# A graph network on one core: 98 target gathers moved ahead, node base in halves, chunks finished in their own turn, row chunks loaded ahead

## The chip, the cores and the metric

The kernel runs on one core of a Trainium2 chip. The metric is the device time of one execution in microseconds, the median of three runs. The engines are named as in the profile: PE (TensorE matmul), PEld (its weight load), DVE (VectorE), ACT (ScalarE), POOL (GpSimd) and SP (SyncE, which only issues DMAs here). A letter q behind a name (SPq, ACTq, POOLq) is the engine's own instruction queue.

## The reference, cut to what matters

There are N = 100000 nodes with 16 features and E = 50000 edges (src, dst), sorted by dst. Four graph layers run one after the other, each on a normalized copy of x and added to it:

```python
h = relu(layernorm(x)); x = x + L0(h, edge_attr_16, ..., src, dst)   # softmax over the edges of a target
h = relu(layernorm(x)); x = x + L1(h, src, dst, edge_weight)         # message summed at src
h = relu(layernorm(x)); x = x + L2(h, edge_attr_8, ..., edge_index)  # 16x16 matrix of each edge times h[src]
h = relu(layernorm(x)); x = x + L3(h, edge_index, ...)               # three GCN layers, then three dense layers
```

Every layer reads rows of a node table at src or dst and sums rows at dst (L1 at src), so there is one gather of 128 rows for each 128 edges again and again.

## The kernel before

The edges are padded to 392 columns of 128 (ET = 392), the nodes to 784 columns (NT = 784). A gather or scatter of one column is one `indirect_dma_start` on POOL. The program is a row of stages with a barrier of all engines between two (`core.end_stage`). A column for an edge chunk comes 14 at a time (G = 14, EC = 28 chunks), for a node chunk also 14 at a time (56 chunks).

- **setup** (lines 262 to 378): loads indices, fills table `a0` with zeros, computes where a target's run of edges starts and ends. POOL does nothing.
- **features** (381 to 443): 14 chunks of the nodes; DVE computes layernorm and relu in operations of 896 elements, the result goes to table `xh`. POOL does nothing.
- **attention** (446 to 755, layer L0): 98 chunks of C = 4 columns. POOL issues for each chunk 4 gathers of targets (line 570, x at dst, needed only in the next stage and so written back to table `xd` by SP), 4 scatters of the chunk two before (line 579) and 4 gathers of sources for the chunk two ahead (line 561). DVE begins a chunk with the multiplication of line 727 and reaches line 746 when ACT has taken the exponentials of line 657; ACT spreads the next chunk's sources (line 647) ahead of these exponentials. At the start of the stage POOL issues the sources of chunks 0 and 1 and then enters the loop.
- **message_sum** (758 to 975, layer L1): POOL gathers and scatters with addition. The change doesn't touch it.
- **edge_layer** (978 to 1117, layer L2): 28 chunks. POOL gathers 14 columns (line 1026). DVE's `prepare` does the layernorm of a chunk (from line 1085 on), `messages` multiplies and reduces the products of PE's projections (lines 1105 and 1107) and ends with a scan (line 116). The order of DVE is prepare(1), messages(0), prepare(2), messages(1) and so on. PE transposes h of a chunk first (line 1055) and projects its edge attributes in 7 groups after it (line 1063), in three PSUM buffers.
- **gcn_first** (1120 to 1228) and **gcn_next** with W = 16 and W = 32 (1270 to 1400): 28 chunks each, gathers at line 1257. gcn_next does `aggregate` of chunk c+1 (lines 1372 and 1374) ahead of `finish` of chunk c (line 1383, then the scan). ACT places the indices of chunk c+2 (line 1265) after the copy of chunk c's transposed rows.
- **NodeBase** (1403 to 1491) runs inside gcn_first and gcn_next with W = 16, once for two edge chunks, over 28 node columns: DVE does layernorm, polynomial, a second layernorm (`vector`, after the even chunk), PE transposes and multiplies (lines 1446 and 1451), DVE adds (`finish`, line 1491, after the odd chunk). ACT (`scalar`) and PE (`tensor`) take their parts at the even chunk.
- Behind the last chunk of such a layer, `lanes.vector` computes what one partition hands to the next, and POOL adds it to the table (line 142) once all rows are stored.
- **node_gcn** (1494 to 1853): POOL brings the edge sums into table `f`: for each of 28 chunks four DMAs load rows from the tables t2, t3a, t3b and t3c (line 1604, three chunks before the first scatter, then one chunk after each), 14 scatters write them (line 1615), and `scattered(e - 1)` after them (lines 1607 and 1608) tells SP, by the semaphore `landed`, that chunk e - 1 is in the table. SP loads a node chunk of f (line 1592) when the edge chunks that it needs have landed; DVE begins it at line 1840; PE, ACT and DVE run a pipeline of 56 node chunks.

Of the kernel before, what the change touches and what calls it, by code (L numbers as in the profile page):

```python
# [16 lines left out]
ALU = mybir.AluOpType  # L17
# [6 lines left out]
P = 128  # L24
# [11 lines left out]
FW = D + D + 2 * D + 4 * D  # L36
FAR = 1 << 20
# [224 lines left out]
def setup(core, io, d, lanes, m):  # L262
# [20 lines left out]
    pen_in, cnt_in, rows_out, cnt_back = sem("pen_in"), sem("cnt_in"), sem("rows_out"), sem("cnt_back")  # L283
    window = lambda k: io["dst_ext"][k:k + EP].rearrange("(p t) -> p t", p=P)
# [96 lines left out]
def features(core, io, d):  # L381
# [8 lines left out]
    inv_in, x_read, x_copied, var_in, root_in, row_in, own = (sem(f"ft_{n}") for n in ("inv_in", "x_read", "x_copied", "var_in", "root_in", "row_in", "own"))  # L390
    blk = lambda ap: ap.rearrange("(p t) w -> p t w", p=P)
    LOOP = NT // GN // 2
    with ctx, nc.Block() as block:
        @block.sync
# [51 lines left out]
def attention(core, io, d, m):  # L446
# [24 lines left out]
    xd_idx, xd_rows = sb("att_xdi", [P, 2, C], I32), sb("att_xdr", [P, 2, C, D])  # L471
# [10 lines left out]
    ratio_in, out_in, rows_in, endi_in = one("ratio_in", "out_in", "rows_in", "endi_in")  # L482
    at_b = io["dst_ext"][1:1 + EP].rearrange("(p t) -> p t", p=P)
# [22 lines left out]
    with ctx, nc.Block() as block:  # L506
        @block.sync
        def _(sp):
# [19 lines left out]
            def keep_targets(c, i, k):  # L528
                sp.wait_ge(xd_got[k], (i + 1) * (C * DMA))
                sp.dma_start(xd[:, cols(c * C, C), :], xd_rows[:, k]).then_inc(xd_kept[k], DMA)  # L530
# [23 lines left out]
        def _(pool):  # L554
# [10 lines left out]
            def gather_targets(c, i, k):  # L565
# [3 lines left out]
                for t in range(C):  # L569
# [23 lines left out]
            scatter(NCH - 1, LOOP - 1, 1)  # L593
            for k in range(2):
# [375 lines left out]
def edge_layer(core, io, d, m, lanes, base):  # L970
# [26 lines left out]
    with ctx, nc.Block() as block:  # L997
# [973 lines left out]
```

## Time and profile before

| what | value |
|---|---|
| median of 3 runs | 6147.85 us (6147.02 to 6151.58) |
| the profiled execution | 6147.27 us, of which 6145.5 us are the span |
| busy: POOL, DVE | 4454.5 us (72%), 3960.9 us (64%) |
| busy: PE, ACT | 2895.6 us (47%), 1407.9 us (23%) |
| granted TensorE clock | 1.000 over the span |
| an f load of one node chunk (896 KB, SP) | 5.9 us from issue to landing |

Nine stages follow one another: setup to 32.5 us, features to 132.4, attention to 1841.3, message_sum to 3132.8, edge_layer to 3681.7, gcn_first to 4220.1, gcn_next W = 16 to 4827.2, gcn_next W = 32 to 5390.0, node_gcn to 6145.5. Busy time of POOL leaves out what the page calls issue, some 0.3 us ahead of each gather, so an engine that waits for nobody shows less than 100%.

### The profile page before, as it was taken

How to read it: one execution, taken by the hardware profiler on the slowest of the kernel's cores; microseconds unless marked ns; L12 is line 12 of the kernel's file. 1: busy time of each engine (PE TensorE's matmuls, PEld its weight loads, DVE VectorE, ACT ScalarE, POOL GpSimd, SP SyncE). 2: the span in 40 equal slices, each digit the busy share in tenths (PEclk: the TensorE clock that was granted, in tenths of full speed). 3: DMA queues.
4: the chain of work that ended last, by engine and by line, in shares of the span. 5: the costliest groups of instructions: out<-in, count | busy, mean ns of one | idle time of the engine just before them, and what ended most of it. 6: DMA issues, size and time to landing. Idle time of an engine off the chain costs nothing. (4 is left out here: it accounts for less than half of the span.)

```text
span 6145.5 us, 56550 instructions
## 1 busy us (share of the span) xinstructions
PE 2895.6 (47%) x11892; PEld 1751.6 (29%) x11892; DVE 3960.9 (64%) x7151; ACT 1407.9 (23%) x3210; POOL 4454.5 (72%) x4040
## 2 busy tenths in 40 slices
PE   0777777777761010101037770001322344449998
PEld 0444444444430010101025550000111222224444
DVE  7999998999887555555547765553444222348886
ACT  1444444444430000000000000000111111125555
POOL 0777777777777888888867757776777577678883
PEclk9999999999999999999999999999999999999999
DMA  5222222222222222222210002222222222255552
GB/s 218 70 54 54 54 54 54 54 54 54 54 45 56 36 28 36 28 36 28 28 10 16 17 19 28 31 31 32 36 30 35 29 36 36 35 138 146 165 148 86
DMA packets 443729, 337.73 MB, mean 55 GB/s; under 512 B 291023, under 2 KB 397760, under 8 KB 443038
## 3 DMA queue, kind: packets, MB, share of 16 engines
q0 software_dynamic: 178432, 81.58, 13.1%
q1 hardware_dynamic: 211192, 232.33, 12.0%
q10 hardware_dynamic: 54054, 23.29, 1.3%
q14 instruction: 37, 0.30, 0.0%
q8 instruction: 14, 0.23, 0.0%
HBM read 190.56 MB, written 152.56 MB: 56 GB/s over the span
## 5 line engine op out<-in xcount | busy, mean ns | idle before, releaser
L614 PE MATMUL p_w<-att_ef,att_w 17*128 17x512 f32 x784 | 704.2, 1075 | 199.7 <-DMA att_ef<-in_ef_t 123.4
L830 POOL DMA_INDIRECT l_nodes<-ms_total,ms_to x392 | 615.9, 1571 | 133.2 <-issue 121.5
L561 POOL DMA_INDIRECT att_xsr<-x_and_h,att_xsi x392 | 450.1, 1148 | 265.9 <-DMA att_xsi<-in_src_s 147.0
L861 PE MATMUL p_ms<-one_only,ms_same_before 128*128 128x49 bf16 x392 | 85.5, 218 | 1072.3 <-DVE ms_same_before L950 1072.3
L570 POOL DMA_INDIRECT att_xdr<-in_x,att_xdi x392 | 448.3, 1144 | 119.5 <-issue 118.9
L1257 POOL DMA_INDIRECT g_rows<-t3a_rows,g_idx x392 | 400.2, 1021 | 173.2 <-issue 121.0
L579 POOL DMA_INDIRECT att_nodes<-att_rows,att_end x392 | 420.2, 1072 | 131.6 <-issue 120.1
L1615 POOL DMA_INDIRECT final_nodes<-fs_rows,end_f x392 | 419.8, 1071 | 119.5 <-issue 119.5
L1257 POOL DMA_INDIRECT g_rows<-t3b_rows,g_idx x392 | 402.2, 1026 | 135.8 <-issue 125.4
L815 POOL DMA_INDIRECT ms_a<-att_nodes,ms_idx x392 | 400.3, 1021 | 138.2 <-issue 104.5
L1257 POOL DMA_INDIRECT gf_rows<-t_rows,gf_idx x392 | 390.2, 995 | 133.7 <-issue 124.7
L1026 POOL DMA_INDIRECT el_rows<-l_nodes,el_idx x392 | 378.1, 965 | 138.8 <-issue 123.9
L1372 DVE TENSOR_TENSOR g_a<-g_rows,y 128x224 f32<-128x224 f32 (+1 forms) x56 | 40.7, 726 | 646.6 <-DMA g_rows<-t3b_rows,g_idx 379.8
L1063 PE MATMUL p_el_w<-el_edge_w,el_ea 9*128 9x256 f32 x784 | 354.5, 640 | 111.1 <-DVE el_prod L1105 111.1
L614 PEld LDWEIGHTS p_w<-att_ef,att_w 17*128 17x128 f32 x784 | 243.6, 325 | 518.6 <-issue 324.1
L605 PE MATMUL p_hb<-ident,att_hs 128*128 128x128 f32 x784 | 218.6, 435 | 345.8 <-ACT att_hs L647 208.9
L861 PEld LDWEIGHTS p_ms<-one_only,ms_same_before 128*128 128x128 bf16 x392 | 46.3, 118 | 1079.8 <-DVE ms_same_before L950 1079.8
L623 PEld LDWEIGHTS p_att_out<-att_sel,att_ratio 128*128 128x128 f32 x1568 | 346.5, 333 | 13.3 <-issue 9.5
L623 PE MATMUL p_att_out<-att_sel,att_ratio 128*128 128x16 f32 x1568 | 336.9, 365 | 13.1 <-DVE att_ratio L708 13.1
L1063 PEld LDWEIGHTS p_el_w<-el_edge_w,el_ea 9*128 9x128 f32 x784 | 250.9, 328 | 204.1 <-DVE el_prod L1105 130.5
L647 ACT COPY att_hs<-att_xsr 128x256 f32<-128x256 f32 x392 | 129.3, 400 | 780.8 <-DMA att_xsr<-x_and_h,att_xsi 779.3
L605 PEld LDWEIGHTS p_hb<-ident,att_hs 128*128 128x128 f32 x784 | 140.3, 217 | 537.1 <-ACT att_hs L647 236.5
(336 smaller groups left out, 7973.3 us busy)
## 6 DMA issues: line engine op xcount, KB each, us to landing
final_nodes<-att_zeros SPq DMA_DIRECT2D x98, 512.0 KB, 2.7
ng_f<-final_nodes SPq DMA_DIRECT2D x56, 896.0 KB, 5.9
ms_srow<-in_src_rows SPq DMA_DIRECT2D x28, 896.0 KB
x_and_h<-ft_row ACTq DMA_DIRECT2D x14, 896.0 KB, 3.6
att_pen<-pen_row SPq DMA_DIRECT2D x98, 128.0 KB, 3.3
t3c_rows<-g_row SPq DMA_DIRECT2D x28, 448.0 KB
fs_rows<-t3c_rows POOLq DMA_DIRECT2D x28, 448.0 KB
ft_x<-in_x SPq DMA_DIRECT2D x14, 448.0 KB
```

Source lines behind the costliest of these rows:

```text
L561: nc.gpsimd.indirect_dma_start(out=xs_rows[:, k, t, :], out_offset=None, in_=d["xh"][:, :], in_offset=bass.IndirectOffsetOnAxis(ap=xs_idx[ ...
L570: nc.gpsimd.indirect_dma_start(out=xd_rows[:, k, t, :], out_offset=None, in_=io["x"][:, :], in_offset=bass.IndirectOffsetOnAxis(ap=xd_idx[ ...
L579: nc.gpsimd.indirect_dma_start(out=d["a0"][:, :], out_offset=bass.IndirectOffsetOnAxis(ap=end_idx[:, k, t:t + 1], axis=0), in_=rows[:, k, ...
L605: mm = nc.tensor.transpose(p_hb[:, t * P:(t + 1) * P], hs[:, k, t, u * P:(u + 1) * P], m["ident"][:])
L614: mm = nc.tensor.matmul(p_w[u][:, q, :], weights[:, (2 * q + u) * P:(2 * q + u + 1) * P], ef[:, k, :], start=True, stop=True)
L623: mm = nc.tensor.matmul(p_out[:, t, :], ratio[:, u, t * P:(t + 1) * P], sel[:], start=(u == 0), stop=(u == 1))
L815: nc.gpsimd.indirect_dma_start(out=a0r[:, k, t, :], out_offset=None, in_=d["a0"][:, :], in_offset=bass.IndirectOffsetOnAxis(ap=idx[:, k, t ...
L830: nc.gpsimd.indirect_dma_start(out=d["a1"][:, :], out_offset=bass.IndirectOffsetOnAxis(ap=to_idx[:, g, t:t + 1], axis=0), in_=total[:, g, ...
L1026: nc.gpsimd.indirect_dma_start(out=rows[:, k, t, :], out_offset=None, in_=d["a1"][:, :], in_offset=bass.IndirectOffsetOnAxis(ap=idx[:, k, ...
L1063: mm = nc.tensor.matmul(p_w[(k * NW + q) % 3][:, j * D * D:(j + 1) * D * D], ea[:, k, 2 * q + j, :], edge_w[:], start=True, stop=True)
L1257: nc.gpsimd.indirect_dma_start(out=rows[:, k, t, :], out_offset=None, in_=table[:, :], in_offset=bass.IndirectOffsetOnAxis(ap=idx[:, k, t: ...
L1615: nc.gpsimd.indirect_dma_start(out=d["f"][:, :], out_offset=bass.IndirectOffsetOnAxis(ap=m["end_f"][:, e * G + t:e * G + t + 1], axis=0), ...
```

## The change

- Of the 392 target gathers, 98 are taken out of the attention loop: 20 are issued by POOL in setup, 56 in features and 22 at the start of attention, behind the sources of chunks 0 and 1; each of the three groups ends with a wait for its own DMAs. Their rows stay in SBUF and POOL writes them to `xd` with one DMA. The loop gathers 3 target columns a chunk instead of 4.
- NodeBase's DVE work is cut in two: `vector` after the even chunk, the second layernorm (`second`) after the odd one, `finish` one turn later, behind the last chunk for the last block. PE's part moves to the odd chunk, ACT's is divided.
- edge_layer does prepare(c), messages(c) in one turn; PE projects three groups before it waits for h and transposes. gcn_next does aggregate(c), finish(c) in one turn.
- node_gcn: SP loads the rows of the first four edge chunks before its constants; POOL loads from chunk 4 on; POOL waits for the scatters of chunk 0 directly behind them.

```diff
+XC = 4
+XT = 3
+EARLY = ET - ET // XC * XT
+EARLY_SETUP = 20
+EARLY_FEATURES = 76
...
+def gather_early_targets(nc, pool, io, early, first, last, idx_in, idx_seen, got):
+
+    pool.wait_ge(idx_in, idx_seen)
+    for t in range(first, last):
+        nc.gpsimd.indirect_dma_start(
+            out=early["rows"][:, t, :], out_offset=None, in_=io["x"][:, :],
+            in_offset=bass.IndirectOffsetOnAxis(ap=early["idx"][:, t:t + 1], axis=0)).then_inc(got, DMA)
+    pool.wait_ge(got, (last - first) * DMA)
...
+        @block.gpsimd
+        def _(pool):
+            gather_early_targets(nc, pool, io, early, 0, EARLY_SETUP, targets_in, DMA, targets_got)
+
         @block.sync
         def _(sp):
+            sp.dma_start(early["idx"][:], window(1)[:, 0:EARLY]).then_inc(targets_in, DMA)
             for dst, src in loads:
                 sp.dma_start(dst, src).then_inc(loaded, DMA)
...
+        @block.gpsimd
+        def _(pool):
+            pool.sem_inc(targets_told, 1)
+            gather_early_targets(nc, pool, io, early, EARLY_SETUP, EARLY_FEATURES, targets_told, 1, targets_got)
...
             def loads(c, i, k):
-                since(sp, xd_got[k], i * (C * DMA))
-                sp.dma_start(xd_idx[:, k, :], at_b[:, cols(c * C, C)]).then_inc(xdi_in[k], DMA)
+                since(sp, xd_got[k], i * (XT * DMA))
+                sp.dma_start(xd_idx[:, k, :], at_b[:, cols(EARLY + c * XT, XT)]).then_inc(xdi_in[k], DMA)
...
-                for t in range(C):
+                for t in range(XT):
                     nc.gpsimd.indirect_dma_start(
                         out=xd_rows[:, k, t, :], out_offset=None, in_=io["x"][:, :],
...
             gather_sources(0, 0, 0)
             gather_sources(1, 0, 1)
+            pool.sem_inc(early_told, 1)
+            gather_early_targets(nc, pool, io, early, EARLY_FEATURES, EARLY, early_told, 1, early_got)
+            pool.dma_start(xd[:, 0:EARLY, :], early["rows"][:]).then_inc(early_kept, DMA)
...
-                    pe.wait_ge(h_in, c + 1)
-                    for q in range(2):
-                        mm = nc.tensor.transpose(p_turn[:, q, :], h[:, k, q * TG:(q + 1) * TG, :].rearrange("p t w -> p (t w)"), m["ident"][:])
-                    mm.then_inc(turn_in, 1)
                     pe.wait_ge(ea_in[k], (i + 1) * DMA)
                     for q in range(NW):
                         n = c * NW + q
+                        if q == 3:
+                            pe.wait_ge(h_in, c + 1)
+                            for g in range(2):
+                                mm = nc.tensor.transpose(p_turn[:, g, :], h[:, k, g * TG:(g + 1) * TG, :].rearrange("p t w -> p (t w)"), m["ident"][:])
+                            mm.then_inc(turn_in, 1)
...
-            prepare(0, 0, 0)
-            for i, final in passes(v, LOOP, last_apart=True):
-                prepare(i, 1, 2 * i + 1)
-                messages(i, 0, 2 * i)
-                if not final:
-                    prepare(i + 1, 0, 2 * i + 2)
-                messages(i, 1, 2 * i + 1)
+            for i, _ in passes(v, LOOP):
+                for k in range(2):
+                    prepare(i, k, 2 * i + k)
+                    messages(i, k, 2 * i + k)
...
                     if k == 0:
-                        node.scalar(act, i)
+                        node.scalar(act, i, 0, 2)
+                    else:
+                        node.scalar(act, i, 2, 3)
+                        node.scalar_turned(act, i)
...
                     if k == 0:
+                        if not is_first(i):
+                            node.finish(v, i - 1)
                         node.vector(v, node_st, i)
                     else:
-                        node.finish(v, i)
+                        node.second(v, node_st, i)
                 st.end_pass()
+            node.finish(v, LOOP - 1)
...
-                    if node and k == 0:
+                    if node and k == 1:
                         node.tensor(pe, i, m["ident"][:])
...
-            aggregate(0, 0, 0)
-            for i, last in passes(v, LOOP, last_apart=True):
-                aggregate(i, 1, 2 * i + 1)
+            for i, _ in passes(v, LOOP):
+                aggregate(i, 0, 2 * i)
+                if node and not is_first(i):
+                    node.finish(v, i - 1)
                 finish(i, 0, 2 * i)
                 if node:
                     node.vector(v, node_st, i)
-                if not last:
-                    aggregate(i + 1, 0, 2 * i + 2)
+                aggregate(i, 1, 2 * i + 1)
                 finish(i, 1, 2 * i + 1)
                 if node:
-                    node.finish(v, i)
+                    node.second(v, node_st, i)
+            if node:
+                node.finish(v, LOOP - 1)
...
+            for e in range(NB):
+                for src, a, w in parts:
+                    sp.dma_start(rows[:, e, :, a:a + w], src[:, e]).then_inc(row_ahead[e], DMA)
             for dst, name in loads:
                 sp.dma_start(dst[:], io[name]).then_inc(consts, DMA)
...
-            for e in range(NB - 1):
-                load_rows(e)
             for e in range(EC):
-                pool.wait_ge(row_in[e % NB], (e // NB + 1) * (4 * DMA))
+                if e < NB:
+                    pool.wait_ge(row_ahead[e], 4 * DMA)
+                else:
+                    pool.wait_ge(row_in[e % NB], e // NB * (4 * DMA))
...
-                if e:
+                if e == 0:
+                    scattered(0)
+                elif e > 1:
                     scattered(e - 1)
-                if e + NB - 1 < EC:
+                if e and e + NB - 1 < EC:
                     load_rows(e + NB - 1)
```

## Rows read from the trace of the kernel before

**Rows 1.** Windows: length, busy us of PE PEld DVE ACT POOL, clock, DMA, GB/s.

```profile
0.00:32.50 32.50, 2.59 (x10) 1.59 (x10) 17.09 (x30) 0.00 (x0) 0.20 (x4) 1.00 0.71 283
32.50:132.40 99.90, 0.00 (x0) 0.00 (x0) 85.75 (x98) 17.93 (x31) 0.00 (x0) 1.00 0.52 193
132.40:1841.30 1708.90, 1239.04 (x3136) 728.81 (x3136) 1535.75 (x1771) 707.80 (x1667) 1318.59 (x1176) 1.00 0.24 57
...
5390.00:6145.50 755.50, 628.84 (x3472) 336.64 (x3472) 544.43 (x1347) 383.71 (x784) 542.41 (x504) 1.00 0.49 138
```

**Rows 2.** The same view, 400 us inside attention.

```profile
200.00:600.00 400.00, 301.92 (x765) 177.58 (x764) 372.46 (x431) 172.36 (x406) 314.58 (x280) 1.00 0.24 54
```

**Rows 3.** Waits, 400 to 1400 us: who waited for whom, total us, times, longest.

```profile
ACT att_hs L647 <- DMA att_xsr<-x_and_h,att_xsi: 493.0, 58, 10.4
...
DVE att_part L746 <- ACT att_ex L657: 62.2, 44, 3.1
```

**Rows 4.** Timeline (start, duration), DVE: start of chunks 3, 11, 97.

```profile
204.57 1.23 DVE L727 TENSOR_TENSOR att_mxv<-p_w,att_hb 128x1024 f32<-128x1024 f32 x1 [0.20 <-DVE att_num L751]
...
332.56 1.22 DVE L727 TENSOR_TENSOR att_mxv<-p_w,att_hb 128x1024 f32<-128x1024 f32 x1 [0.20 <-DVE att_num L751]
...
1807.92 1.23 DVE L727 TENSOR_TENSOR att_mxv<-p_w,att_hb 128x1024 f32<-128x1024 f32 x1
```

**Rows 5.** Timeline, start of attention: POOL's sources of chunks 1 and 2, DVE.

```profile
143.97 0.94 POOL L561 DMA_INDIRECT att_xsr<-x_and_h,att_xsi  x1 [0.31 <-issue]
...
162.38 0.94 POOL L561 DMA_INDIRECT att_xsr<-x_and_h,att_xsi  x1 [12.48 <-DMA att_xsi<-in_src_s]
...
182.45 0.72 DVE L746 TENSOR_TENSOR att_part<-att_mxv,att_ex 128x512 f32<-128x512 f32 x1
```

**Rows 6.** Timeline of attention: a long POOL operation beside one of DVE.

```profile
803.33 1.22 DVE L740 TENSOR_TENSOR att_arg<-att_mxv,att_top 128x1024 f32<-128x1024 f32 x1
803.40 1.97 POOL L570 DMA_INDIRECT att_xdr<-in_x,att_xdi  x1 [0.30 <-issue]
```

**Rows 7.** Timeline of features: one of its long operations.

```profile
99.64 1.09 DVE L163 SCALAR_TENSOR_TENSOR ft_xc<-ft_s,ft_x 128x896 f32<-128x896 f32 x1
```

**Rows 8.** Timeline, end of edge_layer: last rows landed, scan of chunk 26, of 27.

```profile
3641.86 0.39 DVE L1085 TENSOR_TENSOR el_x<-base,el_rows 128x224 f32<-128x224 f32 x1 [3.40 <-DMA el_rows<-l_nodes,el_idx]
...
3655.05 0.66 DVE L116 TENSOR_TENSOR_SCAN el_sums<-el_mask,el_sums 128x240 f32<-128x240 f32 x1
...
3668.85 0.66 DVE L116 TENSOR_TENSOR_SCAN el_sums<-el_mask,el_sums 128x240 f32<-128x240 f32 x1
```

**Rows 9.** POOL's groups: busy us, mean ns, idle before, releasers.

```profile
L1257 POOL DMA_INDIRECT g_rows<-t3a_rows,g_idx x392 | 400.2, 1021 | 173.2 <-issue 121.0 <-ACT g_idx L1265 42.9 <-DVEq L1366 9.4
...
L1604 POOL DMA_DIRECT2D fs_rows<-t_rows x28 | 31.7, 1131 | 7.7 <-DVE ng_tu L1797 7.7
```

**Rows 10.** Timeline, end of gcn_next W = 16: last rows landed, POOL's addition.

```profile
4788.18 0.53 DVE L1372 TENSOR_TENSOR g_a<-g_rows,y 128x224 f32<-128x224 f32 x1 [13.24 <-DMA g_rows<-t3a_rows,g_idx]
...
4818.44 1.61 POOL L142 DMA_INDIRECT t3b_rows<-lane_carry,head_row  x1 [32.03 <-DMA t3b_rows<-g_row]
```

**Rows 11.** Timeline, end of gcn_first: second layernorm, last chunk, product, addition.

```profile
4198.73 0.62 DVE L161 TENSOR_REDUCE gf_nb_s<-gf_nb_x 128x28 f32<-128x448 f32 x1
...
4202.98 0.39 DVE L1214 TENSOR_TENSOR gf_x<-base,gf_rows 128x224 f32<-128x224 f32 x1 [0.16 <-DVE gf_nb_h L1484]
...
4204.65 2.05 PE L1451 MATMUL gf_nb_p_lin<-gf_nb_root_w,gf_nb_turned 113*128 113x112 f32 x8 [0.68 <-ACT gf_nb_turned L1439]
...
4211.32 1.60 POOL L142 DMA_INDIRECT t3a_rows<-lane_carry,head_row  x1 [13.13 <-DMA t3a_rows<-gf_row]
```

**Rows 12.** Timeline of node_gcn: the first scatter and the first of chunk 1.

```profile
5407.27 1.03 POOL L1615 DMA_INDIRECT final_nodes<-fs_rows,end_f  x1 [0.30 <-issue]
...
5429.60 1.02 POOL L1615 DMA_INDIRECT final_nodes<-fs_rows,end_f  x1 [0.30 <-issue]
```

**Rows 13.** Waits from 5405 us to the end.

```profile
DVE node_base L1840 <- DMA ng_f<-final_nodes: 58.2, 3, 45.7
```

More of the change, by code:

```diff
@@ L259, in stage, with setup @@
     return ctx, sb, ps
-def setup(core, io, d, lanes, m):
+def gather_early_targets(nc, pool, io, early, first, last, idx_in, idx_seen, got):
[5 more added lines that the diff above has]
+    pool.wait_ge(got, (last - first) * DMA)
+def setup(core, io, d, lanes, m, early):
     nc, sem = core.nc, core.sem
@@ L378, in _, with features @@
             st.wait()
-def features(core, io, d):
+def features(core, io, d, early):
     nc, sem = core.nc, core.sem
@@ L443, in _, with attention @@
             finish(LOOP - 1, 1)
-def attention(core, io, d, m):
+def attention(core, io, d, m, early):
     nc, sem = core.nc, core.sem
@@ L482, in attention @@
     ratio_in, out_in, rows_in, endi_in = one("ratio_in", "out_in", "rows_in", "endi_in")
+    early_told, early_got, early_kept = one("early_told", "early_got", "early_kept")
     at_b = io["dst_ext"][1:1 + EP].rearrange("(p t) -> p t", p=P)
@@ L593, in _ @@
             scatter(NCH - 1, LOOP - 1, 1)
+            pool.wait_ge(early_kept, DMA)
             for k in range(2):
@@ L1332, in _ @@
                     if node and k == 0:
-                        node.scalar(act, i)
+                        node.scalar(act, i, 0, 2)
+                    elif node:
+                        node.scalar(act, i, 2, 3)
+                        node.scalar_turned(act, i)
             runs.place(act, EC - 1, LOOP - 1, 1)
@@ L1430, in load, with scalar, scalar_turned @@
             sp.dma_start(dst[:].rearrange("p (c j) w -> p c j w", j=G), rows[:, at, :, :]).then_inc(self.rows_in, DMA)
-    def scalar(self, act, i):
+    def scalar(self, act, i, first, last):
+        for r in range(first, last):
+            act.wait_ge(self.var_in, 3 * i + r + 1)
+            self.nc.scalar.activation(self.root[:, r], self.var[:, r], ACT.Sqrt).then_inc(self.root_in, 1)
+    def scalar_turned(self, act, i):
         if is_first(i):
             act.wait_ge(self.ones_in, 1)
-        for r in range(3):
-            act.wait_ge(self.var_in, 3 * i + r + 1)
-            self.nc.scalar.activation(self.root[:, r], self.var[:, r], ACT.Sqrt).then_inc(self.root_in, 1)
         act.wait_ge(self.turn_in, i + 1)
@@ L1478, in vector, with second @@
         tt(self.x2[:], self.x2[:], self.t3[:], ALU.add).then_inc(self.used, 1)
+    def second(self, v, st, i):
+        nc = self.nc
         v.wait_ge(self.used, i + 1)
@@ L1483, in vector @@
         st.wait()
-        stt(self.h2[:], self.xc[:], 0.0, over(self.rs[:], D), ALU.max, ALU.mult).then_inc(self.h_in, 1)
+        nc.vector.scalar_tensor_tensor(self.h2[:], self.xc[:], 0.0, over(self.rs[:], D), ALU.max, ALU.mult).then_inc(self.h_in, 1)
         v.wait_ge(self.h_in, i + 1)
@@ L1571, in node_gcn @@
     rows, row_in, sent, landed = sb("fs_rows", [P, NB, G, FW]), [sem(f"fs_row_in{k}") for k in range(NB)], [sem(f"fs_sent{k}") for k in range(NB)], sem("fs_landed")
+    row_ahead = [sem(f"fs_row_ahead{k}") for k in range(NB)]
     parts, start = [], 0
@@ L1875, in gnn @@
         lanes = Lanes(nc, sb, m["ident"])
-        setup(core, io, d, lanes, m)
-        core.end_stage()
-        features(core, io, d)
-        core.end_stage()
-        attention(core, io, d, m)
-        core.end_stage()
+        with ExitStack() as begin:
+            early = dict(rows=sb("early_rows", [P, EARLY, D], ctx=begin), idx=sb("early_idx", [P, EARLY], I32, ctx=begin))
+            setup(core, io, d, lanes, m, early)
+            core.end_stage()
+            features(core, io, d, early)
+            core.end_stage()
+            attention(core, io, d, m, early)
+            core.end_stage()
         with ExitStack() as ctx:
```

8 lines of the change are left out of this document (5 added, 3 removed).

## The prediction

> **What bounds the kernel now.** I read the busy time by stretch first [rows 1]. The granted clock is 1.00 throughout, so no stage gains or loses by it. POOL is idle in setup (0.20 us) and features (0.00) and carries 1318.6 busy us of attention's 1708.9. Not in that number is the issue time of 0.30 us ahead of each gather: one that nothing hinders takes 0.94 + 0.30 = 1.25 us [rows 5], and in the middle of attention 280 go into 400 us, 1.43 us each [rows 2]. Second, the waits: ACT waits 493 us for gathered sources, DVE 62 us for ACT's exponentials [rows 3]. The sources come last, so POOL bounds attention. Third, DVE's timeline [rows 4]: chunks 3 to 11 come every (332.56 - 204.57) / 8 = 16.0 us, chunks 11 to 97 every (1807.92 - 332.56) / 86 = 17.16. POOL's 12 operations a chunk take 12 x 1.43 = 17.1 us: it started ahead of DVE and had used up that lead by chunk 11; until then DVE's own 16.0 us were the limit. Last, POOL's groups and the ends of the later stages [rows 8 to 13].
>
> The sum is made against the profiled execution, 6147.3 us (span 6145.5 and 1.8 around it), 0.6 below the median of the runs.
>
> **Attention, loop.** With one gather fewer a chunk POOL needs 11 x 1.43 = 15.7 us, less than DVE's 16.0. DVE is late next, and of the 1.4 us a chunk that POOL saves 1.16 count. I take 16.0, with 15.8 to 16.4 for the range.
>
> **Attention, start.** POOL has issued the sources of chunks 0 and 1 at 145.2 [rows 5]. Now come 22 gathers (27.5 us at 1.25, 31.5 at 1.43), the wait for them to land (1.8 us: the last gather of gcn_next W = 16 ends at 4786.4, its rows release DVE at 4788.18 [rows 10]), one store (1.1 us, as its loads [rows 9]), 3 targets (3.8) and only then the sources of chunk 2 (5.0 and 1.8 to land): together 41 to 45, so these land at 186 to 190, and I take 189. Before, they were issued from 162.38 on, since POOL waited 12.48 us for their indices; that wait hides part of the new work. Queued behind the new wait are chunk 0's targets and chunk 2's sources. ACT spreads those sources ahead of the exponentials of chunk 1, and DVE's operation at 182.45 [rows 5] needs these: it comes at about 189 + 1.3 + 0.6 - 0.2 = 190.7, 8.2 later. With the 2 us of setup (below) chunk 2 starts at 188.6 (chunk 3's start less 16.0) + 10.4 = 199.0, chunk 97 at 199.0 + 95 x 16.0 = 1719.0 instead of 1807.9 [rows 4]: **-89**, of which setup's +2 is a part. What follows chunk 97 stays as it is. The target rows of the loop only need to be home at the end.
>
> **Setup.** 20 gathers x 1.25 to 1.43 = 25 to 29 us, behind an index load (3) and ahead of 2 to 3 for landing: about 33, against 32.5 now. **+2**, 0 to +5.
>
> **Features.** 56 gathers beside DVE. Some POOL operations last to the end of a DVE operation with two SBUF inputs: 1.97 us instead of 0.94 where line 740 was started 0.07 us earlier [rows 6]. DVE itself isn't lengthened there, 1.22 like its fellows [rows 4, 6]. In features three of the five long operations of a chunk (1.09 us each [rows 7]) have two such inputs, 3.3 of some 6.45 us. A gather that starts in one at random waits 0.5 x 0.55 = 0.28 us longer: 56 x 1.53 = 86 us, over at about 122 of 132. **0**, hidden by DVE's 85.8 busy us of 99.9; 10 us are left, and then it lengthens the stage one for one. This is an estimate; the lower bound of a gather is 1.25, the upper 1.25 + 1.09 (rival B).
>
> Of this the Trainium skill says ("SBUF — State Buffer", section "A bandwidth-pool intuition that's wrong (but worth ruling out)") that a DVE operation and GpSimd at the shared port exclude each other, and the second is "blocked until DVE-end + ~115 ns". The row above agrees: 803.33 + 1.22 is 804.55, the POOL operation ends at 805.37. By that rule read strictly, with every gather met by such an operation, the sum would be rival B's; with the share of time counted, mine. The row decides only that the block exists; the time behind DVE's end, 0.8 us, is longer than the rule has it.
>
> **edge_layer.** POOL's 14 x 1.27 = 17.8 us a chunk stay the pace. DVE's whole turn of a chunk, from its rows (3641.86) to the next scan of that rhythm, takes 13.8 to 14.4 us, so prepare and messages of one chunk fit into the 17.8, and PE's three groups ahead fit its buffers. The gain is the tail: the rows of chunk 27 land at 3641.86, the scan of 26 stood at 3655.05 and that of 27 at 3668.85 [rows 8]; now 27 takes 26's place. **-14**.
>
> **gcn_first.** POOL paces it with no wait for others. At the end the second layernorm (4198.73 to 4202.82) stood ahead of the last chunk (from 4202.98) and its product ran beside this chunk [rows 11]. Now the order is last chunk (rows at about 4200.0, 5.0 us long), second layernorm (4.1), PE and ACT to 4206.70 from 4202.82 (3.9), addition 0.6, then lanes and POOL 2.8 as before: 4216.4 against 4211.32. **+5**, 0 to +7.
>
> **gcn_next, W = 16.** POOL waits 42.9 us for its indices from ACT [rows 9]: 12 or 13 times 3.3 to 3.6, at each even chunk, where ACT stands behind PE's node part and the whole node layernorm on DVE. With that part divided, the chain of an even turn adds up, operation by operation in the timeline, to 17.2 and of an odd one to 17.5 us, less than POOL's (400.2 + 121.0) / 28 = 18.6 [rows 9], and ACT reaches the indices in time: -43. The tail, from the last rows (4788.18) to POOL's addition (4818.44), is 30.3 us [rows 10]; in the new order aggregate 1.0, PE and ACT 5.4, finish 2.3, second layernorm 4.1, node product 3.9, addition and lanes 4.1: 20.8. -10. Together **-53**; what is late next is POOL.
>
> **gcn_next, W = 32.** No node part; the own-turn chain adds up to 16.2 us against 18.4 of POOL's. **0**.
>
> **node_gcn.** Before, 12 loads at 1.13 us [rows 9] and 3.5 us between them stood ahead of the first scatter (5407.27). Now SP issues them from 5390.5 on; a load of 896 KB takes 5.9 us, so scatters start at about 5397.9, take 17.9 (14 x 1.28), wait about 3 for landing (14 scatters and the loads of chunk 4 are queued behind this wait), and chunk 1 starts at 5418.6 instead of 5429.60 [rows 12]. The 4 loads ahead of chunk 1 go, those ahead of chunk 2 stay: -11. DVE waits for f only 3 times, 58.2 us in all [rows 13], so an earlier start of chunks 0 to 2 moves the whole pipeline. SP's constants now stand behind 3.6 MB; if they are late, +3. **-11**, +3 to -20.
>
> Sum: -89 - 14 + 5 - 53 + 0 - 11 = -162. 6147.3 - 162 = **5985.3**.
>
> **The rivals.**
> A, the sum above, own range 5965 to 6005: 0.63.
> B, features becomes POOL's: each gather waits for a whole operation, 56 x 2.34 = 131 us, stage +34 (131 + 2.5 against 99.9). 6019. For it: the long operations stand back to back; against: 3.3 of 6.45 us only. 0.12.
> C, attention stays POOL's: period 16.4 (11 operations, of which more are met by DVE once DVE has no idle time), 96 x 0.4 = +38. 6023. For it: 15.7 is only 0.3 below DVE's; against: before, POOL made 1.43 beside a DVE that was 93% busy. 0.10.
> D, the index wait in W = 16 stays, moved to the odd chunk where ACT now takes the turned rows: +43. 6027. 0.07.
> E, ends slower: the own-turn order turns three layers from POOL's pace to a chain through DVE, PE and ACT. The slack of a turn is 17.8 - 14.4 = 3.4 in edge_layer, 18.6 - 17.5 = 1.1 in W = 16 and 18.4 - 16.2 = 2.2 in W = 32. If each chain is 5 us longer than the sum of its operations (semaphores, PE restarted for each group), 28 x (1.6 + 3.9 + 2.8) = +232 against 162: 6217. It decides from 4.2 us on. Against it: the waits seen between engines are 0.3 to 0.7 us a step, and a chain has some five. 0.02.
> F, more is gained: period 15.8, node_gcn -20, tails shorter: 5957. 0.05.
> G, the change doesn't act (setup and features end later by what attention gains): 0.01.
>
> **How the numbers follow.** The range holds A and F, and B to D: 5955 to 6035; E and G are left out, and what small misses of several at once give. A difference of 0.2%, 12 us, is about what a measurement of this kernel can tell from no change. Faster by over 0.2%: A, B, C, D, F, 0.97; within: G, 0.01; slower: E, 0.02.
>
> **What would show it.** Setup ends by 35, features 100 us later, with POOL's last gather at about 122 of it (B: the stage ends at 170). DVE in attention starts chunks every 16.0 us and ACT waits for sources hardly at all (C: 16.4 and the wait stays the largest). POOL's wait for line 1265 in W = 16 is under 5 us (D: about 40). In edge_layer and the gcn layers POOL never waits for DVE or PE (E: it does in every turn), and the time between last rows and addition is 20.8. The first scatter of chunk 1 in node_gcn comes 28 us after the stage starts, and DVE waits for f still three times, but 47 us. Wrong would make it: a period of DVE that grows when POOL no longer leaves it idle, or a PE-bound pace at the start of node_gcn.

## The result and the profile after

The changed kernel takes 5998.8 us (median of 4 runs, 5997.35 to 6000.16) against 6148.9 us for the kernel before on the same chip: ratio 0.9755, interval 0.9742 to 0.9768. That is 150 us less; 162 were forecast, and the range (5955 to 6035) holds the time. The profiled execution has a span of 5995.6 us against 6145.5.

Stage by stage, each from its first instruction to that of the next (W = 16 and W = 32 are parted at 4668.7, 8.7 us behind POOL's addition; at 4827.2 before, 8.8 behind it):

| stage | before | after | measured | forecast |
|---|---|---|---|---|
| setup | 32.5 | 34.8 | +2.4 | +2 |
| features | 99.9 | 100.5 | +0.6 | 0 |
| attention | 1709.0 | 1611.1 | -97.9 | -91 |
| message_sum (unchanged) | 1291.4 | 1287.9 | -3.5 | 0 |
| edge_layer | 548.9 | 535.5 | -13.4 | -14 |
| gcn_first | 538.4 | 543.4 | +4.9 | +5 |
| gcn_next, W = 16 | 607.1 | 555.5 | -51.6 | -53 |
| gcn_next, W = 32 | 562.8 | 577.4 | **+14.6** | 0 |
| node_gcn | 755.5 | 749.5 | -6.1 | -11 |

(The forecast of -89 for attention contained setup's +2.) message_sum is the same code in all kernels of this study and took 1287 to 1294 us from its first to its last instruction, so its -3.5 is scatter, and single stages can't be read closer than a few us.

Busy time by stretch of the kernel after (the columns of rows 1), the stages named above in order without message_sum:

```profile
0.00:34.80 34.80, 2.59 (x10) 1.59 (x10) 17.17 (x30) 0.00 (x0) 21.42 (x24) 1.00 0.72 271
34.80:135.30 100.50, 0.00 (x0) 0.00 (x0) 85.94 (x98) 17.91 (x30) 61.27 (x56) 1.00 0.57 196
135.30:1746.40 1611.10, 1233.26 (x3136) 728.59 (x3136) 1528.78 (x1771) 730.34 (x1667) 1255.47 (x1101) 1.00 0.26 60
...
4668.70:5246.10 577.40, 266.70 (x562) 130.43 (x562) 161.37 (x230) 91.83 (x140) 417.70 (x393) 1.00 0.27 34
5246.10:5995.60 749.50, 629.84 (x3472) 336.78 (x3472) 545.77 (x1347) 383.56 (x784) 520.67 (x488) 1.00 0.51 139
```

POOL is now at work in setup and features. In features its 61.3 busy us are 56 gathers beside a DVE whose busy time (85.94) is what it was (85.75 [rows 1]): DVE isn't slowed.

The next lines are for attention. DVE's first operation of chunks 2, 3, 11 and 97:

```profile
198.54 1.22 DVE L759 TENSOR_TENSOR att_mxv<-p_w,att_hb 128x1024 f32<-128x1024 f32 x1 [0.31 <-DVE att_num L783]
...
214.31 1.23 DVE L759 TENSOR_TENSOR att_mxv<-p_w,att_hb 128x1024 f32<-128x1024 f32 x1 [0.20 <-DVE att_num L783]
...
342.06 1.23 DVE L759 TENSOR_TENSOR att_mxv<-p_w,att_hb 128x1024 f32<-128x1024 f32 x1 [0.20 <-DVE att_num L783]
...
1714.58 1.22 DVE L759 TENSOR_TENSOR att_mxv<-p_w,att_hb 128x1024 f32<-128x1024 f32 x1
```

and the waits from 400 to 1400 us (who waited for whom, total us, times, longest), against rows 3:

```profile
ACT att_ex L689 <- DVE att_arg L769: 243.2, 62, 4.2
...
ACT att_hs L679 <- DMA att_xsr<-x_and_h,att_xsi: 129.4, 63, 2.2
```

Chunk 2 starts at 198.5 (forecast 199.0), and from chunk 3 on one comes every (1714.58 - 214.31) / 94 = 15.96 us, all the way; before it was 16.0 up to chunk 11 and 17.16 behind it [rows 4]. ACT's wait for the sources fell from 493.0 to 129.4 us, and the greatest is now for DVE, which is busy for 973.0 of these 1000 us (912.5 before).

POOL's groups of instructions (busy us, mean ns, then idle before and its releasers): W = 32 before, then W = 32 and W = 16 after, the last against rows 9:

```profile
L1257 POOL DMA_INDIRECT g_rows<-t3b_rows,g_idx x392 | 402.2, 1026 | 135.8 <-issue 125.4 <-DVEq L1366 10.3
...
L1293 POOL DMA_INDIRECT g_rows<-t3b_rows,g_idx x392 | 416.1, 1061 | 136.1 <-issue 125.6 <-DVEq L1405 10.5
...
L1293 POOL DMA_INDIRECT g_rows<-t3a_rows,g_idx x392 | 397.4, 1014 | 134.3 <-issue 124.6 <-DVEq L1405 9.4 <-ACT g_idx L1301 0.3
```

In W = 16 the wait for ACT is gone (42.9 to 0.3). In W = 32 the idle time before the gathers is as before, 136 us, but the gathers themselves last 1061 ns instead of 1026 (402.2 us in all before): 13.9 us, nearly the whole loss of the stage. One turn of that stage, POOL and DVE's scan (start us, duration us), first before, then after:

```profile
5022.10 0.94 POOL L1257 DMA_INDIRECT g_rows<-t3b_rows,g_idx  x1 [0.30 <-issue]
...
5022.39 2.16 DVE L116 TENSOR_TENSOR_SCAN g_sums<-g_mask,g_sums 128x960 f32<-128x960 f32 x1
...
5023.35 1.95 POOL L1257 DMA_INDIRECT g_rows<-t3b_rows,g_idx  x1 [0.30 <-issue]
```

```profile
4859.44 0.94 POOL L1293 DMA_INDIRECT g_rows<-t3b_rows,g_idx  x1 [0.30 <-issue]
...
4860.47 2.16 DVE L121 TENSOR_TENSOR_SCAN g_sums<-g_mask,g_sums 128x960 f32<-128x960 f32 x1
4860.69 2.68 POOL L1293 DMA_INDIRECT g_rows<-t3b_rows,g_idx  x1 [0.30 <-issue]
4863.68 0.94 POOL L1293 DMA_INDIRECT g_rows<-t3b_rows,g_idx  x1 [0.30 <-issue]
```

The gather that comes after a scan has begun ends 0.74 us behind the scan's end (4862.63): it lasts 2.68 us instead of 0.94, and the next one starts 2.99 us after it instead of 1.25. In the kernel before, the scan of most turns stood 0.29 us behind a gather's start, not 1.03, and the gather behind it lasted 1.95. The experiments start from there.

The ends of edge_layer, gcn_first and W = 16:

```profile
3557.25 0.66 DVE L121 TENSOR_TENSOR_SCAN el_sums<-el_mask,el_sums 128x240 f32<-128x240 f32 x1
...
4088.17 0.39 DVE L1247 TENSOR_TENSOR gf_x<-base,gf_rows 128x224 f32<-128x224 f32 x1 [1.51 <-DMA gf_rows<-t_rows,gf_idx]
...
4104.41 1.60 POOL L147 DMA_INDIRECT t3a_rows<-lane_carry,head_row  x1 [18.25 <-DVE lane_carry L232]
...
4639.50 0.54 DVE L1411 TENSOR_TENSOR g_a<-g_rows,y 128x224 f32<-128x224 f32 x1 [1.33 <-DMA g_rows<-t3a_rows,g_idx]
...
4660.00 1.61 POOL L147 DMA_INDIRECT t3b_rows<-lane_carry,head_row  x1 [22.33 <-DVE lane_carry L232]
```

The last scan of edge_layer starts 522.9 us behind the stage's start (3034.35); before it was 536.1 [rows 8], so it comes 13.2 us earlier. From last rows to addition: 16.2 us in gcn_first (forecast 16.4), 20.5 in W = 16 (forecast 20.8, before 30.3 [rows 10]). Both additions now wait for the lanes behind the node part and no longer for the stored rows.

The start of node_gcn, whose first instruction is at 5246.11: first scatter and first of chunk 1, then DVE's wait for f from 5260 us on (total us, times, longest):

```profile
5255.99 1.02 POOL L1667 DMA_INDIRECT final_nodes<-fs_rows,end_f  x1 [17.00 <-DMA fs_rows<-t3c_rows]
...
5278.64 0.97 POOL L1667 DMA_INDIRECT final_nodes<-fs_rows,end_f  x1 [5.01 <-DMA final_nodes<-fs_rows,end_f]
```

```profile
DVE node_base L1894 <- DMA ng_f<-final_nodes: 52.9, 3, 38.5
```

The first scatter is 9.9 us behind the start (7.9 forecast), the wait for its landing is 5.0 us (3 forecast), so chunk 1 comes at 32.5 us instead of 28.6, where it had been at 39.6 [rows 12]: -7.1 instead of -11. DVE's wait for f went from 58.2 [rows 13] to 52.9 us; 47 was forecast.

### The profile page after: what moved, and what is told of

The parts are those of the page before. It is cut to its first block and busy times, and to the rows that moved or that the text cites. A ratio compares the mean times of both kernels' runs of the same rounds, so it can differ in the third digit from the quotient of the medians.

```text
span 5995.6 us, 56686 instructions
## 1 busy us (share of the span) xinstructions
PE 2904.4 (48%) x11892; PEld 1748.5 (29%) x11892; DVE 3956.9 (66%) x7151; ACT 1422.4 (24%) x3210; POOL 4457.6 (74%) x4025
## 3 DMA queue, kind: packets, MB, share of 16 engines
q0 software_dynamic: 177360, 78.71, 13.2%
## 5 line engine op out<-in xcount | busy, mean ns | idle before, releaser
L607 POOL DMA_INDIRECT att_nodes<-att_rows,att_end x392 | 530.1, 1352 | 130.9 <-issue 108.2
L1293 POOL DMA_INDIRECT g_rows<-t3b_rows,g_idx x392 | 416.1, 1061 | 136.1 <-issue 125.6
L589 POOL DMA_INDIRECT att_xsr<-x_and_h,att_xsi x392 | 410.3, 1047 | 143.2 <-issue 119.1
L1293 POOL DMA_INDIRECT g_rows<-t3a_rows,g_idx x392 | 397.4, 1014 | 134.3 <-issue 124.6
L598 POOL DMA_INDIRECT att_xdr<-in_x,att_xdi x294 | 292.7, 996 | 89.7 <-issue 80.5
L655 PEld LDWEIGHTS p_att_out<-att_sel,att_ratio 128*128 128x128 f32 x1568 | 346.6, 333 | 14.6 <-issue 10.9
L1384 PE MATMUL g_p_turn<-ident,g_agg 128*128 128x128 f32 (+2 forms) x168 | 50.1, 437 | 533.4 <-DVE g_agg L1413 533.4
L759 DVE TENSOR_TENSOR att_mxv<-p_w,att_hb 128x1024 f32<-128x1024 f32 x196 | 236.9, 1219 | 55.8 <-DVE att_num L783 37.4
L978 DVE TENSOR_SCALAR ms_same<-ms_srow,ms_scol 128x896 bf16<-128x896 int32 x392 | 253.3, 714 | 0.0
```

The costliest lines, as they stand in the source:

```text
L589: nc.gpsimd.indirect_dma_start(out=xs_rows[:, k, t, :], out_offset=None, in_=d["xh"][:, :], in_offset=bass.IndirectOffsetOnAxis(ap=xs_idx[ ...
L598: nc.gpsimd.indirect_dma_start(out=xd_rows[:, k, t, :], out_offset=None, in_=io["x"][:, :], in_offset=bass.IndirectOffsetOnAxis(ap=xd_idx[ ...
L607: nc.gpsimd.indirect_dma_start(out=d["a0"][:, :], out_offset=bass.IndirectOffsetOnAxis(ap=end_idx[:, k, t:t + 1], axis=0), in_=rows[:, k, ...
L655: mm = nc.tensor.matmul(p_out[:, t, :], ratio[:, u, t * P:(t + 1) * P], sel[:], start=(u == 0), stop=(u == 1))
L978: st.did(ts(same[:, g, j * GW:(j + 1) * GW], s_row[:, k, g * GW:(g + 1) * GW], s_col[:, k, g * HG + j:g * HG + j + 1], None, ALU.is_equal))
L1293: nc.gpsimd.indirect_dma_start(out=rows[:, k, t, :], out_offset=None, in_=table[:, :], in_offset=bass.IndirectOffsetOnAxis(ap=idx[:, k, t: ...
```

## The experiments

### The phase of the scan in W = 32

Theory: the stage lost 14.6 us because the scan now starts at another moment of POOL's rhythm of 1.25 us. First, DVE's order of before in this stage alone:

```diff
+            if not node:
+                aggregate(0, 0, 0)
+            for i, last in passes(v, LOOP, last_apart=True):
                 if node:
...
+                else:
+                    aggregate(i, 1, 2 * i + 1)
+                    finish(i, 0, 2 * i)
+                    if not last:
+                        aggregate(i + 1, 0, 2 * i + 2)
+                    finish(i, 1, 2 * i + 1)
```

> The changed kernel, but gcn_next with W = 32 keeps DVE's order of before (the sums of chunk c+1 ahead of the finish of chunk c). Theory (phase): the 28 scans of 2.16 us each hold back one gather of POOL to their end plus 0.75 us; how much that costs depends only on when a scan starts against POOL's gathers (1.02 us behind one now, 0.29 before), so the stage gives back its whole 14.6 us: about 5984. Rival (other transfers or the early change of tables slow the gathers of this stage): its gathers stay at 1061 ns and the time stays at 5999.

Measured 5982.1 us (5978.2 to 5982.5), 0.9727 of before (0.9710 to 0.9743). Its POOL group and a turn:

```profile
L1293 POOL DMA_INDIRECT g_rows<-t3b_rows,g_idx x392 | 400.9, 1023 | 136.0 <-issue 125.5 <-DVEq L1405 10.4
```

```profile
4864.38 0.94 POOL L1293 DMA_INDIRECT g_rows<-t3b_rows,g_idx  x1 [0.30 <-issue]
...
4864.67 2.16 DVE L121 TENSOR_TENSOR_SCAN g_sums<-g_mask,g_sums 128x960 f32<-128x960 f32 x1
...
4865.63 1.95 POOL L1293 DMA_INDIRECT g_rows<-t3b_rows,g_idx  x1 [0.30 <-issue]
```

The loss is that of the order (and not of the early gathers: the kernel with these alone, below, has 1022 ns in this stage). It doesn't yet say that it is the phase and not the longer chain. So the order stays new, and DVE gets one more operation ahead of the scan, in two lengths:

```diff
+    spare = sb(n_ + "spare", [P, 480])
...
                 v.wait_ge(out_read, (c + 1) * NG)
+                if not node:
+                    nc.vector.memset(spare[:], 0.0)
                 runs.scan(v, adds, c, k)
```

> The changed kernel with one more DVE operation ahead of each scan of gcn_next with W = 32: a memset of 480 elements, about 0.43 us. Theory (phase): the scan starts 1.02 + 0.43 - 1.25 = 0.20 us behind a gather instead of 1.02, the gather behind it lasts 1.86 instead of 2.68 us in 22 of 27 turns; the stage gets 17 us shorter (12 to 20) though DVE does 12 us more: about 5982. Rival (the stage is longer because each chunk's chain through DVE and PE is longer in its own turn): 28 x 0.43 = +12 us, 6011.

Measured 5981.7 us (5980.1 to 5985.1), 0.9729 (0.9713 to 0.9745): 17 us faster than the changed kernel, with 28 x 0.46 = 13 us more work on DVE.

```profile
4875.35 0.94 POOL L1293 DMA_INDIRECT g_rows<-t3b_rows,g_idx  x1 [0.30 <-issue]
4876.14 0.46 DVE L1427 MEMSET g_spare<- 128x480 f32 x1 [0.17 <-DVE g_sums L1423]
...
4876.60 0.94 POOL L1293 DMA_INDIRECT g_rows<-t3b_rows,g_idx  x1 [0.30 <-issue]
4876.71 2.16 DVE L121 TENSOR_TENSOR_SCAN g_sums<-g_mask,g_sums 128x960 f32<-128x960 f32 x1
4877.84 1.78 POOL L1293 DMA_INDIRECT g_rows<-t3b_rows,g_idx  x1 [0.30 <-issue]
```

The scan now begins 0.11 us behind a gather. That gather isn't touched, and the next comes when 1.13 us of the scan are over instead of 0.22: it lasts 1.78 us instead of 2.68. The longer padding (960 elements):

> The same with a memset of 960 elements, about 0.83 us. Theory (phase): the scan starts 0.60 us behind a gather, the gather behind it lasts about 2.27 us; the stage gets 7 us shorter (3 to 10), less than with half the padding: about 5992. Rival (chain): 28 x 0.83 = +23 us, 6022.

Measured 5987.4 us (5985.6 to 5997.6), 0.9736 (0.9720 to 0.9753): 11 us faster than the changed kernel where 3 to 10 were expected, and less than with half the padding, as expected. In the profiled execution, the slowest of the four, message_sum, which isn't touched, took 6.8 us more than in the changed kernel's. The scan starts mostly 0.62 us behind a gather, and its successor lasts 2.28 us:

```profile
4867.34 0.86 DVE L1427 MEMSET g_spare<- 128x960 f32 x1 [0.27 <-DVE g_sums L1423]
4867.69 0.95 POOL L1293 DMA_INDIRECT g_rows<-t3b_rows,g_idx  x1 [0.30 <-issue]
...
4868.31 2.16 DVE L121 TENSOR_TENSOR_SCAN g_sums<-g_mask,g_sums 128x960 f32<-128x960 f32 x1
4868.94 2.28 POOL L1293 DMA_INDIRECT g_rows<-t3b_rows,g_idx  x1 [0.30 <-issue]
```

The gather at 4867.69 begins 0.35 us into the memset, which still has 0.51 us to go, and lasts 0.95 us: the memset doesn't hold it.

Over the turns of these kernels, before and after among them, the successor's time is 1.66 us plus the distance from the last gather's start to the scan's: 0.11 gives 1.78, 0.29 gives 1.95, 0.62 gives 2.28, 1.02 gives 2.68. That is a straight line, as a full block until the scan's end plus 0.75 us makes it. The Trainium skill ("SBUF — State Buffer", section "A bandwidth-pool intuition that's wrong (but worth ruling out)") has the second one "blocked until DVE-end + ~115 ns". The trace agrees that the end of the scan decides; what follows it here is 0.75 us, most of an undisturbed gather (0.94). How much of these 0.75 us is still the block and how much the gather's own work isn't shown.

### The node base in W = 16

The forecast put the 42.9 us of POOL's wait down to the division of the node base. This kernel leaves the base whole, all else is new:

```diff
                     if node and k == 0:
-                        node.scalar(act, i, 0, 2)
-                    elif node:
-                        node.scalar(act, i, 2, 3)
+                        node.scalar(act, i, 0, 3)
                         node.scalar_turned(act, i)
...
-                    if node and k == 1:
+                    if node and k == 0:
                         node.tensor(pe, i, m["ident"][:])
...
                 aggregate(i, 0, 2 * i)
-                if node and not is_first(i):
-                    node.finish(v, i - 1)
                 finish(i, 0, 2 * i)
                 if node:
                     node.vector(v, node_st, i)
+                    node.second(v, node_st, i)
                 aggregate(i, 1, 2 * i + 1)
                 finish(i, 1, 2 * i + 1)
                 if node:
-                    node.second(v, node_st, i)
-            if node:
-                node.finish(v, LOOP - 1)
+                    node.finish(v, i)
```

> The changed kernel, but in gcn_next with W = 16 the node base is not divided: its DVE part, ACT's and PE's stand whole at the even chunk, its last addition behind the odd chunk; each chunk is still finished in its own turn. Theory (the division removes POOL's wait for its indices from ACT): the wait of 3.3 to 3.6 us comes back 12 or 13 times, +43 us, and the stage's tail changes by under 5 us: about 6042. Rival (finishing a chunk in its own turn removed the wait): 5999, no wait of POOL for ACT.

Measured 5996.5 us (5995.8 to 5997.3), 0.9752 (0.9733 to 0.9772). The theory fell: of the 42.9 us of wait of before only 3.0 are there.

```profile
L1293 POOL DMA_INDIRECT g_rows<-t3a_rows,g_idx x392 | 397.5, 1014 | 134.1 <-issue 121.7 <-DVEq L1403 9.4 <-ACT g_idx L1301 3.0
```

From the stage's start to POOL's addition it takes 544.6 us, 2.2 less than the changed kernel (546.8): undivided, the second layernorm lies ahead of the last chunk again. Then is the order of the turns what did it? The converse, the base in halves with DVE's order of before:

```diff
+            if node:
+                aggregate(0, 0, 0)
+            for i, last in passes(v, LOOP, last_apart=True):
                 if node:
+                    aggregate(i, 1, 2 * i + 1)
+                    if not is_first(i):
+                        node.finish(v, i - 1)
+                    finish(i, 0, 2 * i)
                     node.vector(v, node_st, i)
...
+                    if not last:
+                        aggregate(i + 1, 0, 2 * i + 2)
+                    finish(i, 1, 2 * i + 1)
                     node.second(v, node_st, i)
```

> The changed kernel, but gcn_next with W = 16 keeps DVE's order of before (sums of chunk c+1 ahead of the finish of chunk c), with the node base in halves. Theory, formed after the undivided node base brought no wait back (the own-turn order alone removed POOL's wait for ACT): the wait comes back, in part at least, +20 to +45 us: 6019 to 6044. Rival (either edit alone is enough): no wait of POOL for ACT, the stage within 5 us of the changed kernel's: 5999.

Measured 6000.8 us (5999.5 to 6002.1), 0.9753 (0.9733 to 0.9772), the stage within 1 us of the changed kernel's:

```profile
L1293 POOL DMA_INDIRECT g_rows<-t3a_rows,g_idx x392 | 387.6, 989 | 138.2 <-issue 127.7 <-DVEq L1405 9.3 <-ACT g_idx L1301 1.2
```

From the stage's start to POOL's addition it takes 547.7 us: 598.3 before, 546.8 with both edits, 544.6 and 547.7 with one of them. POOL's addition in the two kernels, the undivided base first; the idle time in brackets is that since the last gather:

```profile
4659.76 1.61 POOL L147 DMA_INDIRECT t3b_rows<-lane_carry,head_row  x1 [20.26 <-DMA t3b_rows<-g_row]
```

```profile
4662.97 1.61 POOL L147 DMA_INDIRECT t3b_rows<-lane_carry,head_row  x1 [29.01 <-DVE lane_carry L232]
```

Each of the two edits alone removes POOL's wait for its indices; by which step of the chain each does so isn't shown. The tail is another matter: it was 32.0 us before and is 22.3 with both edits, 20.3 with the order alone and 29.0 with the halves alone, so the order brings it. That the stage is as short with the halves alone comes from its gathers, 387.6 us against 397.4 with both edits: in the trace only 12 of them end 0.75 us behind DVE's scan of this stage (1.2 us long), against 23, and these lose 5.4 us against 14.9. It is the phase of the section above, met by chance, and not a gain of the halves.

### Attention: who is the limit, and is the gain its own

With 196 early targets, two a chunk in the loop and the 98 more at the start of attention:

```diff
-XT = 3
+XT = 2
```

> The changed kernel with 196 early targets instead of 98, 2 a chunk in the loop instead of 3; the 98 more stand at the start of attention. Theory (DVE is the limit of attention now, 15.97 us a chunk): the chunk period stays 15.9 to 16.0, and the start is 98 x 1.25 = 122 us later: about 6121. Rival (POOL is still the limit): the period falls to 10 x 1.44 = 14.4 to 14.6, 95 x 1.4 = 133 us come back, about 5988.

Measured 6131.2 us (6122.7 to 6131.4), 0.9961 (0.9945 to 0.9977). Chunks 3 and 97:

```profile
339.90 1.23 DVE L759 TENSOR_TENSOR att_mxv<-p_w,att_hb 128x1024 f32<-128x1024 f32 x1 [0.20 <-DVE att_num L783]
...
1840.08 1.23 DVE L759 TENSOR_TENSOR att_mxv<-p_w,att_hb 128x1024 f32<-128x1024 f32 x1
```

(1840.08 - 339.90) / 94 = 15.96 us, unchanged with one operation of POOL fewer a chunk. DVE is the limit, and the 98 gathers moved cost their whole 125 us (chunk 3 at 339.90 instead of 214.31); 122 were expected.

The kernel before with the early gathers alone (the later stages as before):

> The kernel before with the early gathers alone (20 in setup, 56 in features, 22 at the start of attention, 3 targets a chunk in the loop); edge_layer, the GCN layers and node_gcn as before. Theory (the stages are separated by barriers, so their gains add): setup +2.4, features +0.6, attention -98: 95 us faster than before, about 6054. Rival (part of attention's gain comes back later, for the targets' rows are stored otherwise and message_sum reads them): under 85 us faster, 6064 or more.

Measured 6050.9 us (6046.4 to 6051.7), 0.9836 (0.9821 to 0.9851): 100 us faster than before, a little over the 95. The gain is the part's own: attention takes 1610.4 us here and 1611.1 in the changed kernel.

### How much features can hide

Twelve gathers more in features, twelve fewer at the start of attention:

```diff
-EARLY_FEATURES = 76
+EARLY_FEATURES = 88
```

> The changed kernel with 68 early gathers in features instead of 56, 10 at the start of attention instead of 22. Theory (features' gathers are hidden as long as 1.40 us each fit into 99.9): 68 x 1.40 = 95 us, the stage keeps its length, and chunk 2 of attention starts 5 to 7 us earlier, since DVE's own work is late next there: about 5993. Rival (the features stage is lengthened, or the start is held by the index loads anyway): 5999 to 6005.

Measured 6006.2 us (6005.2 to 6008.9), 0.9763 (0.9746 to 0.9779): 7 slower. Of the theory one half held: chunk 2 of attention starts 56.9 us behind the stage's start instead of 63.1. But features became 6 us longer, though its last gather ends 9 us before the stage does:

```profile
131.65 0.95 POOL L271 DMA_INDIRECT early_rows<-in_x,early_idx  x1 [0.30 <-issue]
141.37 0.81 SPq L539 DMA_DIRECT2D att_xsi<-in_src_s  x2
```

What lies between is a drain of POOL's queue at the end of its block (the view of that line's instructions: count, shortest, median and longest ns, first and last start):

```profile
L415 POOLq DRAIN  x1: 5603/5603/5603, 135.0 to 135.0; - x1
```

In the changed kernel it stands at 115.3 and takes 4.6 us, beside DVE's work:

```profile
L415 POOLq DRAIN  x1: 4623/4623/4623, 115.3 to 115.3; - x1
```

So POOL's last gather in features has to end some 8 us ahead of the stage's end: 2.4 for landing and 5.6 for the drain. The drain grows with the gathers: it took 1.69 us behind the 20 of setup and 4.62, 5.11 and 5.60 behind 56, 62 (the last version below) and 68 of features, 0.08 us for each gather. The chunk period of attention was 16.00 us here instead of 15.96, 4 us over the stage; why is open.

### The wait behind the first scatters of node_gcn

```diff
-                if e == 0:
-                    scattered(0)
-                elif e > 1:
+                if e:
                     scattered(e - 1)
```

> The changed kernel, but node_gcn tells SP of chunk 0's scatters after those of chunk 1, as before, instead of waiting for them at once. Theory: the 5.0 us that POOL waits go, chunk 1's scatters start at 27.8 us of the stage instead of 32.5, node chunk 1 starts that much earlier and the whole pipeline with it: the stage gets 4 to 5 us shorter, about 5994.5. Rival (node chunk 0, whose rows are now asked for later, or SP behind its constants, is what sets the start): 5999 or 1 to 3 us slower.

Measured 5999.2 us (5997.7 to 6000.4), 0.9750 (0.9733 to 0.9766): the same as the changed kernel. That misses the 5994.5 expected. In the profile node_gcn is 3.9 us shorter from its first to its last instruction (744.8 against 748.7), as expected, and the stages ahead of it, which weren't touched, are 7 us longer in sum. DVE begins the second node chunk 62.0 us behind the stage's start in the changed kernel and 58.6 here:

```profile
5308.09 0.39 DVE L1894 TENSOR_TENSOR node_base<-node_base,ng_f 128x224 f32<-128x224 f32 x1 [11.90 <-DMA ng_f<-final_nodes]
```

```profile
5311.67 0.39 DVE L1892 TENSOR_TENSOR node_base<-node_base,ng_f 128x224 f32<-128x224 f32 x1 [8.48 <-DMA ng_f<-final_nodes]
```

The first node chunk starts at the same time in both (40.3 and 40.1 us). POOL tells of chunk 0's scatters at 31.7 and 31.6 us, but SP asks for the first rows of f only when it has issued its constants, at 35.4 and 35.2 us. So the wait directly behind chunk 0's scatters brought the first node chunk nothing and cost the second 3.4 us. The total alone doesn't settle it, for the other stages scatter by more; the stage does: node_gcn takes 748.5 to 750.5 us, up to the end of the program, in the eight kernels of this study that begin it as the changed kernel does, and 745.5 and 744.9 in the two without this wait.

### A version of all of it

The node base undivided in gcn_first and W = 16, 62 gathers in features, the short padding, and no wait behind chunk 0's scatters:

> The changed kernel with five edits that the stages speak for: node base undivided in gcn_first (-5) and in W = 16 (-2), 62 early gathers in features and 16 at the start of attention (-6, with no landing behind the last store of features), the memset of 480 elements ahead of W = 32's scans (-17), chunk 0's scatters told behind chunk 1's (-4). Theory (they add): -34, about 5965. Rival (the undivided node base of gcn_first and the order of the stages shift other phases, or features grows again): 5970 to 5985.

Measured 5966.6 us (5962.4 to 5967.3), 0.9699 of before (0.9686 to 0.9712), 32 us faster than the changed kernel and the best of the study. Its stretches from attention on (message_sum, edge_layer and W = 16 left out):

```profile
135.10:1742.60 1607.50, 1233.34 (x3136) 728.64 (x3136) 1531.44 (x1771) 729.97 (x1667) 1252.99 (x1095) 1.00 0.25 60
...
3569.60:4106.50 536.90, 44.76 (x170) 34.85 (x170) 282.18 (x641) 50.65 (x167) 390.40 (x393) 1.00 0.23 32
...
4660.00:5220.20 560.20, 266.69 (x562) 130.52 (x562) 168.10 (x258) 91.96 (x140) 402.66 (x393) 1.00 0.26 35
5220.20:5965.10 744.90, 629.47 (x3472) 336.64 (x3472) 544.03 (x1347) 383.36 (x784) 521.19 (x488) 1.00 0.51 140
```

gcn_first has 6.2 us less, W = 32 17.2, node_gcn 4.6, attention 3.6. So the division of the node base is only a cost: 6.2 us in gcn_first and, once the order of the turns is new, 2.2 in W = 16.

## Why the prediction was right, and where not

- **Attention** held in its mechanism and nearly in its size: DVE's 16.0 us became the limit (measured 15.96, and 15.96 again with one gather fewer), the start cost what the working said (chunk 2 at 198.5 against 199.0). The 7 us more are 95 x 0.04 = 4 and a tail 1.5 us shorter; the rest is below what single stages tell. Rival C is out.
- **Setup and features** held: +2.4 and +0.6. The gathers took 1.40 us each in features (1.53 estimated) and ended at 113.7, 79 us behind the stage's start (90 estimated). Rival B, a whole DVE operation for each, is out. Not seen: the drain behind them. "10 us are left" was wrong for that: with 68 gathers, whose end (132.6) lay within the stage's old length, it grew by 6.
- **edge_layer** and **gcn_first**: -13.4 and +4.9 for -14 and +5, the tails as worked out from rows 8 and 11.
- **gcn_next, W = 16**: the size held (-51.6 for -53), the reason given for 43 of it did not. The step "With that part divided [...] ACT reaches the indices in time" is refuted as the only cause: undivided but in the new order 3.0 us of the wait are left, and with the halves in the old order 1.2. The tail's 10 come from the new order, as forecast. What the working had not asked is what each of the two does without the other; that the size still held is luck as far as the division goes, for without it the stage is 2 us shorter. Rival D (the wait stays) is out.
- **gcn_next, W = 32**: this is the step that failed. "the own-turn chain adds up to 16.2 us against 18.4 of POOL's" (0) asked only whether DVE's chain is longer than POOL's turn. It isn't, and POOL waits for nobody more than before. (POOL's turn before was 18.9 us on average from first gather to first gather, not 18.4, which only adds to that slack.) But the order also moves the scan against POOL's gathers, and one gather a turn then stands still for 0.7 us more: (2.55 - 1.99) x 27 = 15 us. The same lock had been weighed for features, where POOL had room, and not where POOL is the pace.
- **node_gcn**: right mechanism, mis-sized terms: the first rows took 9.9 us (four loads that SP issues over 4.6 us, then landing) for 7.9, and the wait for scatters 5.0 for 3; the stage gained 6.1 for 11. The constants behind the rows, counted with +3 if late, did hold back the first load of f by 3.7 us.
- Rival E (slower) did not come near: no turn is bound by its chain. What came in its place in W = 32 was smaller and of another kind.
- **The total** of 150 for 162 hides two misses that partly cancel: W = 32 lost 14.6 us that were forecast as 0, and attention brought 7 more than forecast.

## What to carry to other kernels

Where an engine runs without a pause and sets the pace, moving work of *another* engine can change its time even if that work is hidden: read how long its own instructions last before and after, not only its waits, and look at which instruction of the neighbour stands beside each long one. Such a loss has a phase, and an operation of half a microsecond at the right place can be worth 17 us. And where two edits go in together, each must be asked alone whether it removes the wait, before the sum is made from both; here one of them, the division, was not needed. An equal stage time is no proof of an equal cause: in W = 16 a longer tail and shorter gathers cancelled.

## What the runs showed of the hardware

- An indirect DMA of POOL that started between 0.2 and 1.2 us into DVE's scan of 960 elements (2.16 us) ended 0.75 us behind the scan; one that started 0.11 us before the scan wasn't touched.
- A memset of DVE didn't hold a gather back: one that began with 0.51 us of the memset left lasted 0.95 us.
- POOL's drain at the end of a block took 1.69, 4.62, 5.11 and 5.60 us behind 20, 56, 62 and 68 gathers; work given to POOL in such a stage needs that much room behind its end.
- Among DVE's operations of features (the long ones of 1.09 us) a gather took 1.40 us on average from start to start, against 1.25 unhindered.
